# Step size two steps ahead, the last four states multiplied a step later, and a first FFN product begun on 14 of 16 tiles

## The diff under test

The step size is computed two steps ahead and has three buffers; the projection is issued three steps ahead, its first part before the output sum of the step before. ScalarE issues the decays of the first two groups of a step at the end of the step before, ahead of the weight slices and of evictions. GpSimd carries and multiplies the fourth group of step k-1 in step k, between the inputs of step k+1. Weight slices are spread otherwise over the steps (three in each of the first 8, two in the next 8). The first FFN product begins with 14 tiles whose inputs and weights are loaded during the last steps; the last two tiles are normalised, rounded and transposed between its first products, and go straight to SBUF. In the FFN, a product that begins a weight slice waits for each eighth of the weights, GpSimd issues the loads of raw weights, the moments of 15 tiles are taken in one go, and transposes for the second product start a tile later.

```diff
@@ PE, scan stage (pe_xproj itself, with its wait for s_dt >= k, is not changed)
         pe_xproj(e, 0, 0, ND)
         pe_xproj(e, 1, 0, ND)
+        pe_xproj(e, 2, 0, ND)
         last = head
         for k in range(NK):
+            if k + 3 < NK:
+                pe_xproj(e, k + 3, 0, 6)
             if k >= 1:
                 if last:
                     e.wait_ge(s_me, last)
                 pe_ysum(e, k - 1)
-            if k + 2 < NK:
-                pe_xproj(e, k + 2, 0, 6)
             if (k, 0) in at_step:
...
-            if k + 2 < NK:
-                pe_xproj(e, k + 2, 6, 11)
+            if k + 3 < NK:
+                pe_xproj(e, k + 3, 6, 11)
...
-            if k + 2 < NK:
-                pe_xproj(e, k + 2, 11, ND)
+            if k + 3 < NK:
+                pe_xproj(e, k + 3, 11, ND)
@@ ScalarE, scan stage
         for k in range(NK):
             c, dh = divmod(k, ND)
-            for n in range(4):
-                act_decay(e, k, 0, n)
-            for n in range(4):
-                act_decay(e, k, 1, n)
-                if n < 3 and k + 1 < NK:
-                    act_softplus(e, k + 1, n)
+            if k + 1 < NK:
+                act_a0(e, k + 1)
+            if k + 2 < NK:
+                for step in range(3):
+                    act_softplus(e, k + 2, step)
             for n in range(4):
                 act_decay(e, k, 2, n)
-            if k + 1 < NK:
-                act_a0(e, k + 1)
...
             if k >= 1:
                 act_y(e, k - 1)
-            act_dxx(e, k)
             for n in range(4):
                 act_decay(e, k, 3, n)
+            act_dxx(e, k)
             if (k, 0) in at_step:
                 act_evict(e, at_step[k, 0])
-            for n in range(first_of[k], first_of[k + 1]):
-                act_slice(e, n)
-            if (k, 1) in at_step:
-                act_evict(e, at_step[k, 1])
             if dh in (1, 2) and c >= 1:
                 y_norm(c - 1, dh - 1)
...
+            if k + 1 < NK:
+                for n in range(4):
+                    act_decay(e, k + 1, 0, n)
+            if dh in (5, 6) and c >= 1:
+                r_round(c - 1, dh - 5)
+            for n in range(first_of[k], first_of[k + 1]):
+                act_slice(e, n)
+            if (k, 1) in at_step:
+                act_evict(e, at_step[k, 1])
+            if k + 1 < NK:
+                for n in range(4):
+                    act_decay(e, k + 1, 1, n)
@@ VectorE, scan stage
             for k in range(NK):
-                scan(k, 0)
-                if k + 1 < NK:
-                    step_size(k + 1)
-                carry(k, 0)
-                times_c(k, 0)
...
+                for j in range(4):
+                    scan(k, j)
+                    if j == 1 and k + 2 < NK:
+                        step_size(k + 2)
+                    fill(k, j)
+                    if j != PG:
+                        carry(k, j)
+                        times_c(k, j)
@@ GpSimd, scan stage
                 pool_dxt(e, k + 1)
                 pool_u(e, k + 1, 0)
                 pool_q(e, k + 1)
+            if k >= 1:
+                pool_carry(e, k - 1, PG)
+                pool_times_c(e, k - 1, PG)
+            if k + 1 < NK:
                 pool_u(e, k + 1, 1)
+                pool_fix(e, k + 1, 0)
                 pool_u(e, k + 1, 2)
-                pool_fix(e, k + 1, 0)
                 pool_u(e, k + 1, 3)
-            for j in range(NDG, 4):
-                pool_carry(e, k, j)
-                if k + 1 < NK and j == 3:
-                    pool_fix(e, k + 1, 1)
-                pool_times_c(e, k, j)
+                pool_fix(e, k + 1, 1)
@@ TensorE, FFN
             for tb in range(NTB):
                 i = fs * NTB + tb
+                if tb == 0 and fs < 2:
+                    e.wait_ge(s_w1l[fs], 16)
                 if fs == 0 and tb % 4 == 0:
                     e.wait_ge(s_x1l[tb // 4], 16)
+                if i == 0:
+                    e.wait_ge(s_sc, 4 * NK)
+                if fs == 0 and tb >= NTB - 2:
+                    evicted(e, ("q", tb, 1))
...
                 for dc in range(ND):
+                    if tb == 0 and fs >= 2 and dc % 2 == 0:
+                        e.wait_ge(s_w1q, 8 * (fs - 2) + dc // 2 + 1)
...
-                if fs == NFS - 1 and 4 <= tb < 12:
-                    pe_t2(e, 0, tb - 4)
+                if i in (9, 11):
+                    pe_misc(e, ("q", NTB - 2 + i // 11, 0))
+                    pe_misc(e, ("q", NTB - 2 + i // 11, 1))
+                if fs == NFS - 1 and 5 <= tb < 13:
+                    pe_t2(e, 0, tb - 5)
```

More of the change, by code:

```diff
@@ L35 @@
 HR = 6
-NDG = 3
-NPG = 4 - NDG
+PG = 3
+DG = [j for j in range(4) if j != PG]
 EPS = 1e-5
@@ L174, in build_nc @@
     wq = sb("wq", 128, WS, FP8)
+    app = sb("appT", 128, ND * NST)
+    hst = sb("hst", 128, ND * NST)
+    place["at"] = base + 65536
+    xlt = [sb(f"xlt{i}", 128, ND * TC) for i in range(2)]
+    bbf = sb("bbf", 128, NST * TC)
+    cbf = sb("cbf", 128, NST * TC)
+    wxt = [sb(f"wxt{i}", 128, ND * 128) for i in (1, 0)][::-1]
+    ub = sb("ub", 128, UR * 4 * TC)
+    hcb = sb("hcb", 128, HR * 4 * TC)
+    wxbc = sb("wxbcT", 128, ND * 32)
+    spt = [sb(f"spt{i}", 128, TC) for i in range(2)]
+    dtb = [sb(f"dtb{i}", 128, TC) for i in range(3)]
+    dxt = [sb(f"dxt{i}", 128, TC) for i in range(2)]
+    dxx = [sb(f"dxx{i}", 128, TC) for i in range(2)]
+    a0t = sb("a0t", 128, 2 * NST)
+    qt = sb("qt", 128, 2 * NST)
     bcb = sb("bcb", 32, TC)
+    dpp = sb("dppT", 128, ND)
     a_ps = [pbank[:, i * 1024:(i + 1) * 1024] for i in range(2)]
@@ L192, in build_nc @@
     e_at = place["at"]
-    b1b = [sb(f"b1b{i}", 128, 512) for i in range(2)]
     hb = [sb(f"hb{i}", 128, 512) for i in range(3)]
     gb = [sb(f"gb{i}", 128, 512) for i in range(4)]
+    b1b = [sb("b1b1", 128, 512)]
     f_at = place["at"]
@@ L199, in build_nc @@
     gmn = sb("gmn", 128, NTB * NFS)
+    b1b.insert(0, sb("b1b0", 128, 512))
     res = sb("res", 128, D)
+    dq2 = sb("dq2", 128, NTB)
+    qa2 = sb("qa2", 128, NTB)
+    mn2 = sb("mn2", 128, NTB)
+    rpw = sb("rpw", 128, NTB)
+    lnv = sb("lnv", 128, NTB)
+    vag = sb("vag", 128, 2 * NTB)
+    gam = sb("gam", 128, NTB)
+    gtm = sb("gtm", 128, 2 * NTB)
+    gmt = sb("gmt", 128, 2 * NTB)
     w2s = [sbat(f"w2s{i}", 128, NFC * 512, FP8, w2_at[i]) for i in range(4)]
@@ L318, in build_nc @@
             misc_at(k0 + 11, 0, ("x", c + 1, 4))
[L319 to L322, removed]
+            misc_at(k0 + 11, 1, ("x", c + 1, 5))
+            misc_at(k0 + 12, 0, ("x", c + 1, 6))
+            misc_at(k0 + 12, 1, ("x", c + 1, 7))
+            misc_at(k0 + 13, 0, ("bc", c + 1, 0))
             misc_at(k0 + 13, 1, ("bc", c + 1, 1))
@@ L340, in evicted @@
         e.wait_ge(s_me, misc[key] + 1)
-    slices = [("sum", 0, i) for i in range(NW)] + [("sum", 1, i) for i in range(10)]
-    slices += [("round", 0, i) for i in range(8)] + [("sum", 1, i) for i in range(10, NW)]
+    slices = [("sum", 0, i) for i in range(NW)] + [("sum", 1, i) for i in range(20)]
+    slices += [("round", 0, i) for i in range(8)] + [("sum", 1, i) for i in range(20, NW)]
     first_of = {}
@@ L348, in build_nc @@
         first_of[k] = at
-        at += 2 if k < 8 else 1
+        if k < ND:
+            at += 3 if k < 8 else 2
+        elif k % ND not in (5, 6) and at < len(slices):
+            at += 1
     first_of[NK] = at
+    assert at == len(slices)
     def w_src(m, i):
@@ L398, in sp_c_load @@
     def sp_c_load(e, c, g):
[L399 to L402, removed]
+        if c >= 1 and g != PG:
+            e.wait_ge(s_hc, 3 * (c * ND - 1) + DG.index(g) + 1)
+        if c >= 1 and g == PG:
+            e.wait_ge(s_mp, c * ND)
         e.dma_start(out=cbf[:, g * 1024:(g + 1) * 1024],
@@ L427, in sp_ssm @@
         sp_wxt(e, 2)
+        sp_wxt(e, 3)
         for k in range(NK):
             c, dh = divmod(k, ND)
[L430 to L434, removed]
+            if dh == 0 and c >= 1 and PG == 3:
+                sp_c_load(e, c, 3)
+            if k + 4 < NK:
+                sp_wxt(e, k + 4)
             if dh == 2 and c >= 1:
@@ L468, in sp_ssm @@
             if dh == 15 and c + 1 < NCH:
-                for g in range(NDG):
+                for g in range(3 if PG == 3 else 4):
                     sp_c_load(e, c + 1, g)
+            if k == NK - 6:
+                e.wait_ge(s_xp, NK - ND)
+                e.wait_ge(s_dtx, NK - ND)
+                e.wait_ge(s_dxx, NK - ND)
+                sp_xq_load(e, 0, 4)
+                sp_b1(e, 0)
+            if k == NK - 2:
+                sp_w1s_load(e, 0, NK - 1)
             for n in range(first_of[k], first_of[k + 1]):
@@ L490, in v2_at @@
     def v2_at(i):
-        return (i // 3) * 2 + i % 3 if i < 192 and i % 3 < 2 else None
+        i -= 15
+        return (i // 3) * 2 + i % 3 if 0 <= i < 192 and i % 3 < 2 else None
     def sp_v2(e, j):
@@ L508, in w2_stored, with t2_of @@
             e.wait_ge(s_v2t[i], 16 * 16)
```

(169 more changed lines are left out.)

137 lines of the change are left out of this document (53 added, 84 removed).

## The program it belongs to

```python
def reference(x, A_log, D, W_xproj, w1, b1, w2, b2):      # x: (8, 2048, 2048) f32
    x = x + _layernorm(ssm(_layernorm(x), A_log, D, W_xproj))
    x = x + _layernorm(ffn(_layernorm(x), w1, b1, w2, b2))
    return x

def ssm(x, A_log, D, W_xproj):                            # 16 states for each of 2048 channels
    x_proj = einsum('bld,ed->ble', x, W_xproj)
    dt = softplus(x_proj[..., :2048]); B = x_proj[..., 2048:2064]; C = x_proj[..., 2064:]
    A = -exp(A_log)
    # for each token t:
    #   h = exp(dt_t * A) * h + dt_t * B_t * x_t
    #   y_t = sum over the states of h * C_t, + D * x_t

def ffn(x, w1, b1, w2, b2):                               # 2048 -> 8192 -> 2048
    h = gelu(bitlinear(x, w1, b1))
    return bitlinear(h, w2, b2)

def bitlinear(x, w, b):
    # x: layer norm, then rounded to 8 bits with a scale for each token
    # w: rounded to -1, 0, 1 with one scale, the mean of |w|
    return einsum('bsd,fd->bsf', xq, wq) + b
```

## Baseline

| | |
|---|---|
| median of 3 runs | 4304.83 us (4303.79 to 4309.42) |
| the profiled execution: its time, span of its slowest core | 4319.76 us, 4318.2 us |
| busy share: TensorE, VectorE, ScalarE, GpSimd | 83%, 68%, 54%, 43% |
| VectorE busy, 500 to 2000 us (scan stage) | 1297.6 us |
| scans, 500 to 2000 us | 347 (four make a step) |
| last scan ends, first FFN product starts | 2246.6 us, 2306.7 us |
| TensorE busy, 2500 to 3000 and 3500 to 4318 us | 475.2 and 785.9 us |
| TensorE idle ahead of FFN products and transposes, for VectorE's `xq2` | 61.6 us in 23 waits |
| the same, for ScalarE's `w1s` | 44.0 us in 14 waits |

### Its profile

One profiled execution on the slowest core, in us unless ns is written; L12 is line 12 of the kernel. 1 busy time (PEld: TensorE's weight loads), 2 busy tenths in 40 slices (PEclk: granted clock), 3 DMA queues, 4 the chain that ended last, 5 costly groups with the idle time before them and its releaser, 6 DMA issues.

```text
span 4318.2 us, 61134 instructions; the slowest of 8 cores (4277.2 to 4318.2 us)
## 1 busy us (share of the span) xinstructions
PE 3570.4 (83%) x18692; PEld 2392.4 (55%) x18692; DVE 2938.9 (68%) x3374; ACT 2311.4 (54%) x4182; POOL 1845.4 (43%) x1428
## 2 busy tenths in 40 slices
PE   6787777867767777777756999999996999999998
PEld 5776666766757667676652444444442444444443
DVE  5889889898888988888974666676666333333331
ACT  5767767667687676776754766777331111111110
POOL 5877777877777777777760111111110000000000
PEclk8888988888888888888887999999998999999998
DMA  6654454444554545445426777888535233332330
GB/s 209 202 180 147 163 180 156 160 153 163 180 157 146 195 147 195 144 151 180 142 94 222 244 222 232 270 259 260 168 123 196 88 117 108 108 104 92 108 108 34
DMA packets 167987, 702.10 MB, mean 163 GB/s; under 512 B 18800, under 2 KB 27632, under 8 KB 122992
## 3 DMA queue, kind: packets, MB, share of 16 engines
q1 hardware_dynamic: 163056, 664.65, 47.7%
q0 software_dynamic: 4608, 33.56, 2.2%
HBM read 578.33 MB, written 119.80 MB: 162 GB/s over the span
## 4 chain that ended last, share of the span: by engine, by line
PE 51%; DVE 22%; issue 12%; ACT 7%; POOL 5%; DMA 2%; DVEq 1%; SPq 0%; ACTq 0%; POOLq 0%
PE pb L1426 18%; PE pb L1446 18%; PE pb L1359 7%; DVE pb L1008 6%; DVE hcb L1008 4%; DVE hcb L1024 4%; PE pb L1343 4%; POOL hcb L1257 3%; ACT pb L668 2%; POOL ub L1216 2%; PE pb L1317 1%; DVE bnst L925 1%; PE pb L1408 1%; ACT wsl L593 1%; DVE tok L958 1%
## 5 line engine op out<-in xcount | busy, mean ns | idle before, releaser
L1216 POOL TENSOR_TENSOR ub<-dxt,bbf 128x1024 f32<-128x1024 f32 x512 | 1229.9, 2413 | 18.7 <-POOL dxt L1203 0.4
L1359 PE MATMUL pb<-identT,hcb 128*128 128x128 f32 x4096 | 670.2, 335 | 542.4 <-POOL hcb L1257 542.4
L1008 DVE TENSOR_TENSOR_SCAN pb<-pb,ub 128x1024 f32<-128x1024 f32 x384 | 881.6, 2296 | 226.6 <-ACT pb L668 186.3
L668 ACT ACTIVATE pb<-dtb,appT 128x255 f32<-128x255 f32 x2048 | 867.8, 462 | 283.1 <-DVE pb L1008 153.1
L1426 PE MATMUL pb<-w1s,xq1t 128*128 128x512 fp8e4 x4096 | 924.0, 390 | 66.0 <-ACT w1s L828 44.0
L1359 PEld LDWEIGHTS pb<-identT,hcb 128*128 128x128 f32 x4096 | 627.2, 178 | 587.7 <-issue 586.3
L1343 PE MATMUL pb<-xlt,wxt 128*128 128x256 f32 x4096 | 931.9, 382 | 8.8 <-DMA wxt<-wxpt 5.5
L1446 PE MATMUL pb<-w2s,xq2t 128*128 128x512 fp8e4 x4096 | 919.2, 384 | 0.0
L1343 PEld LDWEIGHTS pb<-xlt,wxt 128*128 128x128 f32 x4096 | 764.2, 191 | 108.2 <-issue 12.7
L1426 PEld LDWEIGHTS pb<-w1s,xq1t 128*128 128x128 bf16 x4096 | 408.2, 100 | 578.1 <-issue 120.9
L1446 PEld LDWEIGHTS pb<-w2s,xq2t 128*128 128x128 bf16 x4096 | 399.4, 99 | 466.2 <-issue 46.5
(11 more groups left out here) (106 smaller groups left out, 2891.6 us busy)
## 6 DMA issues: line engine op xcount, KB each, us to landing
wxt<-wxpt SPq DMA_DIRECT2D x128, 1024.0 KB, 7.3
wsl<-w1t SPq DMA_DIRECT2D x72, 1024.0 KB, 4.9
wsl<-w2t SPq DMA_DIRECT2D x64, 1024.0 KB, 4.8
gp<-w2t SPq DMA_DIRECT2D x128, 512.0 KB, 5.5
g_s<-gb SPq DMA_DIRECT2D x256, 256.0 KB, 3.1
gp<-g_s SPq DMA_DIRECT2D x128, 512.0 KB, 4.5
w1r<-w1t SPq DMA_DIRECT2D x112, 512.0 KB, 5.3
tok<-x SPq DMA_DIRECT2D x32, 1024.0 KB, 8.8
```

The lines of the kernel that those rows point to most:

```text
L668: e.activation(out=a_ps[g % 2][:, n * TC + 1:(n + 1) * TC], in_=dtb[k % 2][:, 1:TC], func=AF.Exp, scale=app[:, dh * NST + s:dh * NST + s + ...
L1008: e.tensor_tensor_scan(out=out, data0=a_ps[g % 2], data1=ub[:, u:u + 4 * TC], initial=0.0, op0=ALU.mult, op1=ALU.add).then_inc(s_sc, 1)
L1216: e.tensor_mul(ub[:, at_:at_ + 4 * TC].rearrange("p (n t) -> p n t", n=4), dxt[k % 2].unsqueeze(1).to_broadcast([128, 4, TC]), bbf[:, j * ...
L1359: e.matmul(dst, hcb[:, at_:at_ + 128], ident[:, :], start=(n == 0), stop=False, is_transpose=True)
```

## Forecast, written ahead of the run

The prediction took a longer scan-stage loop, with the output sum behind a projection waiting for the step size, as the bound. It summed 4304.8 + 480 - 110 to about 4670 us, range 4470 to 4790.

## Measured

The kernel now needs 11.5% more time.

The changed kernel is slower: its fastest executions took 4800.46 and 4804.52 us against about 4304 us before, a ratio of 1.1152 (95% interval 1.1132 to 1.1172). In most of its executions, the profiled one among them, some cores ran at a lower granted clock and took longer, so the rows here are of core 1, which was not touched by that, and are set beside core 1 of the kernel before.

The account below looks back on a forecast made before the run.

Parts of the forecast that it names:

- The loop that was forecast: Scan stage: step size, projection, output sum, eviction, decays, fourth scan in series; the last scan ends 19.7 us after scan 0.
- The way in which the time was to end faster: Scan stage: the output sum does not hold up the decays in steady state; about 3995 us, chance of faster 0.09.
- the 200 us that were put on better-placed decays: Scan stage: ScalarE's new order can remove VectorE's wait for decays behind weight slices, about 200 us over 128 steps.
- GpSimd's later multiply comes off the path, but nothing waits for it any more: GpSimd in the scan stage: its later multiply leaves the path and holds nothing up; no gain in time was credited.
- the length of a step: Scan stage: a step of four scans takes 21.2 us instead of 17.3, near +480 us over 128 steps.
- fills, norms and slices: End of a scan step: fills behind scan 3 add 1.1 us on average, norms and front-loaded weight slices about 0.4.
- The gain behind the scan stage: After the last scan: about 50 us from earlier FFN products, some 60 from finer weight waits and earlier transposes; 110 us.
- the burst of 3.4 us of transposes: TensorE in the kernel before: after 5.4 us of idling, 16 products took 3.44 us, the next 16 took 1.91.

## Afterwards

### Why the prediction had the direction and missed the size

The forecast was 4670 us with a range up to 4790; the kernel took about 4801 us, 11.5% more than before.

**The main cause: TensorE's output sum comes late in the step, and two things hold it.** The sum over the states of step k-1 stands in TensorE's queue behind the first part of the projection of step k+3, which waits for a step size that VectorE writes after scan 1 of step k. It also needs GpSimd's multiply of the fourth group, which the change put behind a small product that waits for ScalarE's first decay of the next step. The multiply ends at about the same time as the step size (in one step at 1288.59 and 1288.72 us; 0.1 us before it on average), but the first part of the projection then takes 5.0 us more, so in the changed kernel TensorE's order decides and the sum starts 5.1 us after the multiply has ended. ScalarE's last four decays and VectorE's third multiply stand behind the sum, and the fourth scan behind these. With the sum issued ahead of the projection again, core 1 took 4522.7 us instead of 4784.0; with GpSimd's multiply alone put ahead of the small product, 4777.0 us; with both, 4106.7 us, against 4294.4 us in the kernel before. The first is worth 261 us, the second 7 us by itself, no more than cores differ among themselves, both together 677 us.

**The loop that was forecast is there.** It was said that TensorE would start the projection 6.4 us after scan 0, that the sum would stand behind it, and that the fourth scan would end 19.7 us after scan 0. In one step TensorE started 6.6 us after scan 0 and the fourth scan ended after 19.2 us; on average it was 7.2 and 20.8 us. The way in which the time was to end faster, that the sum would not hold up the decays, did not come true: in 1500 us ScalarE waits 635 us for the sum, with the last decays behind its eviction, and VectorE's third multiply 217 us. Nor would the 200 us that were put on better-placed decays have come in full: with both orders put right VectorE still waits 0.9 us a step for decays, where it waited 1.6, and of the 188 us that core 1 then gains on the kernel before, the scan stage has 34 and what follows it 152.

**A step that failed: "GpSimd's later multiply comes off the path, but nothing waits for it any more".** The sum waits for it. In the changed kernel this is hidden, since TensorE's own queue brings the sum 5.1 us later; with the sum ahead of the projection it showed as 465 us of 1500 us, and it held the gain of that edit to 261 us. The claim did not move the forecast of the changed kernel, but as an account of the kernel it was wrong, and it spoilt the expectation for the sum put ahead of the projection (4050 us, measured 4547).

**The term that was mis-sized, and with it the forecast: the length of a step, forecast 21.2 us against 17.3, measured 22.2 against 17.1.** That is 646 us over 128 steps, where 480 were forecast. Averages over steps 4 to 124 of core 1 show where the additional 1 us a step lies:
- TensorE starts 7.2 us after scan 0, not 6.4: 0.8 us more. Scan 1 starts 4.4 us after scan 0 on average, where 3.65 us were taken from one pair of scans of the kernel before, the third and the fourth of a step.
- The first part of the projection takes 5.0 us, not 4.4: 0.6 us more, some 77 us over the stage. Single steps have 4.2 to 5.5 us.
- The sum ends 3.8 us after the first part, where 4.4 were forecast: 0.6 us less.
- From the end of the sum to the end of the fourth scan it is 4.8 us, not 4.5: 0.3 us more.
- From there to the next scan 0 it is 1.5 us, as forecast for fills, norms and slices. The first 16 steps alone took 386 us against some 352 in later chunks; with the slices spread as before they took 344 us.

The rest is in the arithmetic: 3.9 us over 128 steps is 499 us and not 480, and the step before was taken from the middle of the stage (17.3 us), where the whole stage gives 17.1 us, about 23 us.

**The gain behind the scan stage was larger than forecast, 155 us against 110.** The first product starts 10.4 us after the last scan where it started after 63.8 us (53 us, forecast 50). The waits for weight slices (42.9 us) are gone, those for `xq2` fell from 59.6 to 23.4 us, and a wait of 4.9 us for VectorE is gone: 84 us. The first product's instructions are busy 887.5 us instead of 915.9 us, 28 us that the forecast did not have. This sums to 165 us; a new wait of 8.6 us for the last rounded tile takes some of it back. These parts are read from the traces; no run took one of them out.

**TensorE's restart is a cost of every step.** After 8.9 us without work its granted clock was 0.50, the 1.2 GHz level, and 12 instructions took 4.38 us where they take 2.83. The Trainium skill, "TensorE: Matmul & The Clock Gate", in the part on HAM oscillation (HAM is its name for the clock gate), describes a kernel whose every tile starts cold because it waits before each; the trace agrees, with a first part of 5.0 us on average. The same page of the Trainium skill, in "What's actually happening", puts the ramp at under 1% of a typical kernel; here it comes in every step, and the projection's instructions are busy 1221 us instead of 946, 275 us or 5.7% of the span. Not all of that is new: in the kernel before it was the sum that came first after the idle time, and it was busy 674 us where it is now 501, so the two together are busy 101 us longer. What the restart costs the span was not measured by itself, since no run took it away: with 2 instead of 12 projection instructions ahead of the sum, the sum took 5.5 us on average instead of 3.9.

### What to carry to other kernels

When work is moved earlier in an in-order queue, list what now stands behind it. Here a projection that was only meant to run ahead took the place of the sum on which ScalarE and VectorE wait in the same step. Before crediting an operation with being off the path, list all the conditions of its consumer and when each ends; the one that ends last hides the others. Here mending the last gave 261 us, until the next one held; mending only the next one gave nothing of note, mending both 677 us. An instruction that waits for another engine holds up all that stands behind it in its queue, so put ahead of it the work that others wait for.

### What the runs showed that was not expected

The slow restart of TensorE costs more when 128x256 float32 products come first than the burst of 3.4 us of transposes in the kernel before had suggested: the 12 instructions took 4.2 to 5.5 us, 1.4 to 2.7 us more than at the faster rate, in every step but the first. The length of the idle time ahead of them says little about it: 4.5 us after 2.5 us of idling, 4.2 to 5.5 us after 9.9 us.

The first FFN product of the changed kernel ran at a granted clock of 1.00 in stretches without waits (500.00 us busy of 500), as it did with the sum ahead of the projection, with GpSimd's multiply moved or not, where the kernel before, with a wait of about 3 us for each weight slice, had 0.97 and was busy 475.48 of 500 us.
